# Attention value matmuls issued as a run instead of one by one between other matmuls

## The edit

All tiles of a unit are now issued where the unit's turn comes, before the other work of that tick. The tables of ticks are the same, and so is the number of instructions.

```diff
-            def rest(fill):
-                for _ in fill:
-                    pass
-
             def step(p, att=True, nxt=True, nxt2=True, last=True, tail=True, prep=None):
-                fill = iter(())
                 for s in range(TICKS):
-
                     if last:
                         for k in due(PE_AT, "values", s + TICKS):
-                            rest(fill)
-                            fill = values(p + -1, k // UNITS, k % UNITS)
+                            for _ in values(p + -1, k // UNITS, k % UNITS):
+                                pass
                     if att:
                         for k in due(PE_AT, "values", s):
-                            rest(fill)
-                            fill = values(p, k // UNITS, k % UNITS)
+                            for _ in values(p, k // UNITS, k % UNITS):
+                                pass
                     for _ in tick(p, s, att, nxt, nxt2, last, tail, prep):
-                        next(fill, None)
-                rest(fill)
+                        pass
```

## The program it belongs to

```python
h = layernorm(x) * (1 + ca) + sa
q, k, v = (einsum('bxy,iyk->bxik', h, W).reshape(16, 4, 1024, 64) for W in (Wq, Wk, Wv))
wei = where(causal, einsum('hbqd,hbkd->hbqk', q, k) * 64 ** -0.5, -inf)
out = softmax(wei) @ v                      # the value matmuls
out = out.reshape(4, 1024, 1024) @ proj_w.T + proj_b
x = x + ga * out
h = layernorm(x) * (1 + cb) + sb
gate, up = fp4_linear(h, w_gate), fp4_linear(h, w_up)
x = x + gb * fp4_linear(silu(gate) * up, w_down)
```

## Baseline

| what | value |
|---|---|
| time, median of 3 (lowest to highest) | 1821.68 us (1820.12 to 1823.28) |
| the profiled execution: time; span | 1820.79 us; 1819.1 us |
| PE busy | 1703.8 us (94%) |
| DVE busy | 1383.6 us (76%) |
| ACT busy | 727.8 us (40%) |
| granted TensorE clock, mean | 0.966 |
| po L1153, 4608 instructions: PE busy | 664.2 us |
| wait of PE at L1117 for m_col of L868 | 14.5 us in total, 32 times, longest 1.3 us |
| PE busy of 300 us, window 1000:1300 | 297.86 us |
| ten instructions of L1153 in a row (five tiles) | first starts at 924.90 us, what follows them at 925.94 us |

### Profiler output for the unedited kernel

The page is one execution under the profiler, slowest core; times in us unless marked ns, Lnnn a source line. Parts: engine busy times, 40 slices in busy tenths (PEclk is TensorE's granted clock), DMA queues, the critical chain, the costliest instruction groups (busy, mean ns, idle before and its releaser), DMA issues.

```text
span 1819.1 us, 31921 instructions
## 1 busy us (share of the span) xinstructions
PE 1703.8 (94%) x11390; PEld 1529.0 (84%) x11390; DVE 1383.6 (76%) x3383; ACT 727.8 (40%) x1430; POOL 218.2 (12%) x521
## 2 busy tenths in 40 slices
PE   2479999999999999999999999999999999999984
PEld 1368888988989989888889898889898888898983
DVE  4666878778777787787878877878787778788764
ACT  2233444444444444443444444444444444444420
POOL 1001111111111111101111111011111110111000
PEclk7678999999999999999999999999999999999996
DMA  7113332333333323333323233233222332332210
GB/s 151 52 46 98 84 77 72 91 86 87 85 97 77 78 76 91 85 85 88 97 74 79 79 91 85 83 91 96 73 77 82 91 85 79 94 95 72 68 51 31
DMA packets 196310, 149.01 MB, mean 82 GB/s; under 512 B 154360, under 2 KB 168696, under 8 KB 194104
## 3 DMA queue, kind: packets, MB, share of 16 engines
q1 hardware_dynamic: 196152, 146.98, 31.1%
HBM read 75.17 MB, written 37.95 MB: 62 GB/s over the span
## 4 chain that ended last, share of the span: by engine, by line
PE 88%; DVE 6%; DMA 3%; issue 2%; SPq 1%; ACT 1%; POOL 0%; DVEq 0%; POOLq 0%; ACTq 0%
PE po L1153 23%; PE mx L1110 9%; PE sT L1131 8%; PE sT L1133 8%; PE pF L1058 6%; PE pS L1058 6%; PE pS L1060 5%; PE pF L1060 5%; PE pF L1062 5%; PE pS L1062 5%; PE pS L1087 3%; DVE mx L868 2%; PE pF L1173 1%; DMA area<-v_scr 1%; PE mx L1117 1%
## 5 line engine op out<-in xcount | busy, mean ns | idle before, releaser
L1153 PEld LDWEIGHTS po<-area 128*128 128x128 f32 x4608 | 696.4, 192 | 41.1 <-DMA area<-v_scr 3.8
L1153 PE MATMUL po<-area 128*128 128x65 f32 x4608 | 664.2, 259 | 3.1 <-DMA area<-v_scr 2.6
L689 ACT ACTIVATE area<-sT 128x512 f32<-128x512 f32 (+1 forms) x640 | 344.1, 555 | 404.4 <-PE sT L1133 402.8
L868 DVE CUSTOM_DVE_ANT_0 mx<-mx,mask_b 128x128 f32<-128x128 f32 (+7 forms) x512 | 389.7, 767 | 139.2 <-PE mx L1110 132.2
L1131 PE MATMUL sT<-q_st,k_st 128*128 128x512 f32 (+3 forms) x768 | 293.3, 388 | 2.0 <-DMA q_mx<-m_rows 1.8
L1133 PE MATMUL sT<-q_mx,k_one 65*128 65x512 f32 (+3 forms) x768 | 282.6, 376 | 0.0
L1110 PE MATMUL mx<-k_st,q_st 128*128 128x512 f32 (+3 forms) x768 | 272.7, 388 | 9.6 <-DVE m_col L868 9.1
L602 POOL TENSOR_SCALAR_AFFINE_SELECT area<-area 128x128 f32<-128x128 f32 (+1 forms) x384 | 133.5, 352 | 939.4 <-ACT area L689 939.2
L674 ACT COPY tok<-pS 128x512 f32<-128x512 f32 x192 | 112.2, 585 | 224.5 <-PE pS L1062 224.5
L1058 PE MATMUL pS<-w_hi,h_hi 128*128 128x512 f32 x384 | 172.1, 448 | 9.8 <-DVE q_st L858 5.5
L1110 PEld LDWEIGHTS mx<-k_st,q_st 128*128 128x128 f32 x768 | 144.2, 192 | 32.0 <-DVE m_col L868 17.0
(11 more groups left out here) (136 smaller groups left out, 2587.3 us busy)
## 6 DMA issues: line engine op xcount, KB each, us to landing
k_st<-k_st SPq DMA_DIRECT2D x32, 512.0 KB, 4.2
q_mx<-q_st SPq DMA_DIRECT2D x64, 256.0 KB, 4.8
v_scr<-tok SPq DMA_DIRECT2D x64, 256.0 KB, 2.1
area<-v_scr SPq DMA_DIRECT2D x64, 256.0 KB, 3.5
o_scr<-o_pos SPq DMA_DIRECT2D x128, 128.0 KB, 2.1
area<-o_scr SPq DMA_DIRECT2D x32, 512.0 KB, 3.2
rows<-mod_scr SPq DMA_DIRECT2D x32, 512.0 KB, 4.0
rows<-mod_scr SPq DMA_DIRECT2D x32, 256.0 KB, 4.3
```

What stands on the lines that cost most here:

```text
L689: a.activation(probs[:, k % SLOTS, 0:UCOLS[u]], sT[:, k % 2, 0:UCOLS[u]], ACT.Exp, scale=SCALE).then_inc(exp_ok, 1)
L868: v.tensor_tensor_reduce(src, src, mask_b[:, (NT - 1 - t) * P:], 1.0, -3e38, ALU.add, ALU.max, accum_out=m_col[:, g, t:t + 1]).then_inc(mx ...
L1153: last = mm(po[:, t % 4, :], probs[:, k % SLOTS, o + P * i:o + P * (i + 1)], v_pos[:, p.par, g, kt, :], start=(u in (0, 3) and i == 0), st ...
```

## On the chip

Change in run time: +2.7%.

The changed kernel takes 1871.14 us (median of four executions, 1864.66 to 1873.30) against 1821.26 us before, ratio 1.0268 with a 95% interval of 1.0256 to 1.0281. That is +49.9 us, where +29 us was forecast and 1866 us was the top of the range.

A forecast was written before the change was run, and what follows sets the result against it. TensorE was taken to bound the kernel (busy 297.86 of 300 us). Tile cost 2, transpose wait 19 and third-group wait 14 us made 35 us, lowered to +29 us: 1851 us, range 1828 to 1866 us.

The forecast's parts named there:

- The transpose of the maxima: At L1117, TensorE's wait of 0.45 us grows as the last maxima matmul ends three tiles later: 31 x 0.6 = 19 us.
- The third group of maxima: Its matmul, without the two tiles before it, waits 0.45 us for the first group's reduction: 31 x 0.45 = 14 us.
- The cost of a tile in either order: On TensorE, a tile costs 0.22 us between matmuls, 0.21 us in a run: -3 to +6 us overall, +2 us likeliest.
- The sum of these, 35 us: Whole kernel: tile cost 2 us, transpose wait 19 us and third-group wait 14 us add to 35 us.
- taking 6 us off: From the 35 us sum a little was taken off, as VectorE and the later order may absorb some: forecast +29 us.
- the second wait: The wait before the third group of maxima for the first group's reduction, forecast at 0.45 us, 14 us in all.

## Afterwards

### Why the prediction was wrong

**The main cause, which was seen.** Issued as a run, three of the twenty units put tiles ahead of matmuls that VectorE was waiting for, and took them out of the time in which TensorE then waits for VectorE. With those three units as runs and the other seventeen drawn tile by tile as before, the kernel took 1858.11 us against 1822.14 us before, 36.0 of the 49.9 us of loss, with the whole growth of the pipeline's step (52.07 to 53.23 us). With all twenty units as runs but two of these runs moved behind the matmuls in question, it took 1818.76 us, less than the 1821.5 us of before. The run itself is nearly free at full clock; its place is what costs. The longer step is 32 us of the loss in the trace (28 steps); the rest, some 17 us, goes with stretches at half clock, which the prediction left out.

**The transpose of the maxima.** It was said that the last maxima matmul ends three tiles later, 0.6 us in each of 31 pairs, 19 us. The wait grew from 0.42 to 0.95 us in a step, and from 14.5 to 29.7 us in total: the mechanism was right and the size close. With this unit alone as a run the kernel lost 21.4 us, 0.53 us of wait in a step and 0.16 us because its four tiles and the matmuls and transposes around them take 1.59 us instead of 1.43 us in that order.

**The third group of maxima.** It was said that without two tiles inside it would wait some 0.45 us for the first reduction, 14 us. With these units alone as runs the kernel lost 12.7 us and its step grew by 0.47 us. Right. The trace calls only 0.28 us of it idle, since the modelled end of the matmul before covers the rest; the distance from start to start tells the cost.

**The cost of a tile in either order.** It was put at +2 us, between -3 and +6 us. With all units as runs and neither wait, the step was 0.20 us shorter while a wait of 0.42 us was gone, so runs cost about 0.2 us in a step, 6 us. It was at the top of its bounds. Most of it, 0.16 us a step, is the cost in the unit at the transpose named above; the seventeen other units added nothing that could be seen (53.23 us a step without their runs, 53.22 us with them).

**The sum of these, 35 us, was about right.** The changed kernel's median step is 1.15 us longer: 28 steps of that are 32 us, and 31 would be 36 us. How much the first three lost can't be read, as the clock changes in them.

**The step that failed: the clock was left out.** The prediction's sum had no term for the granted clock. In the trace after, five of 28 steps have a stretch of 3.4 us at 1.2 GHz, 1.5 us each, 8 us in all; a second trace of the same kernel has four, in other steps. And the end of the span, behind the last transpose of xs (the layer-normalized rows of x), took 159.0 us instead of 149.5 us, with TensorE busy for 15 us at a mean granted clock of 0.54 and two more stretches of 3.4 us. That is some 17 us of the 49.9 us. With the last pairs drawn tile by tile again, and the rest changed, the end took 151.3 us and the kernel 1862.47 us against 1822.14 us before. So the end is worth about 8 us by the traces, the loss being 40.3 instead of 49.9 us. No row of the kernel before showed a clock under 1.00 between 160 and 1770 us, so nothing gave the term a size. It should still have widened the range upward, since the forecast itself put two longer gaps into every step.

**What the runs showed in its place.** In four traces (the changed kernel twice, with its last pairs drawn tile by tile, and with only the three units as runs) there are 21 stretches of 3.4 us at half clock with TensorE fully busy, 17 of them in the 28 steps. Each begins 2.1 to 2.4 us behind the transpose of the maxima, which had waited 0.95 us, and in two of the 21, in the last steps, 1.16 and 1.17 us. The long stretch of the end begins some 1.5 us behind a score matmul that had waited 0.84 us for a DMA; before, this wait was 0.48 us and the clock stayed at 1.00. So half clock came behind a wait each time. That the longer wait is what causes the long stretch of the end was not tested by itself: drawing the last tiles one by one changed the wait and the order together.

**A smaller miss: taking 6 us off.** The forecast allowed for VectorE and the later order to absorb some of the 35 us. Nothing was there to absorb it. VectorE was idle for 0.99 us before its last reduction, so each step was late by all that TensorE was late, and TensorE had no other idle time in which a wait could vanish.

The Trainium skill, "TensorE: Matmul & The Clock Gate", section "A second HAM failure mode: psum-queue depth-cycling", tells of a kernel that cycles through the banks of PSUM (the memory that TensorE writes to), and whose frequent short idle times between groups of matmuls let the clock move to and fro between its two levels. The traces here agree that short idle times can go with it: in the ten microseconds before each of the 21 stretches TensorE was idle once, for 0.95 to 1.17 us.

**What stays open.** In the 28 steps, the two longer waits each alone brought no stretch at half clock, though the one at the transpose was 0.95 us there too; both together brought one, and both together with all units as runs four to seven. Each of these counts is from one trace, or two, and the executions of the changed kernel differ by 9.3 us among themselves (1864.05 to 1873.30 us). So it is shown that the stretches follow the wait at the transpose and keep to no fixed place. That the second wait has a part is not shown, one stretch against none being too few, and neither is what decides in which step: in the three traces that have several, the long steps begin 54.7, some 215 or some 321 us apart, that is one, four or six steps, which points to a regular cause and not to chance.

### What to carry to other kernels

When work is moved between two matmuls, look at what reads the result of the first and what the second waits for: filler that leaves a time in which the engine must wait costs its full length, once in every turn of the pipeline, and filler put ahead of a matmul that an idle engine waits for costs it again. Read from the timeline whether that engine stood idle before its reduction; if it did, nothing absorbs the delay. On a TensorE that is 99% busy, add to the price of new gaps a term for the clock (here some 17 of 50 us), and let the range reach up to it.

### What the runs showed of the hardware

- Stretches of 3.4 us at 1.2 GHz came in some steps of the changed kernel, though TensorE was busy for 389.94 of 400 us (window 300:700) and fully busy in the stretches themselves. The only idle times listed in such a step are 0.95 us, 2.1 to 2.4 us before the stretch, and 0.28 us, some 15 us earlier.
- In the last steps all three traces in which every unit was a run to the end (the changed kernel twice, and the one with two runs moved) show a fully busy TensorE at half clock for nearly 14 us: 15 us at a mean of 0.54 in the changed kernel, and 20 us at 0.66 in the one with two runs moved, whose end took 154.5 us. With the tiles drawn one by one in those steps the ends took 148.8 to 151.3 us, and no such stretch is in them.
- A float32 tile of 65 columns (two weight loads and two matmuls) costs 0.21 to 0.22 us whether it stands in a run or between 512-column matmuls: twelve tiles from 933.34 to 935.97 us in the changed kernel are 0.219 us each, and before, a 512-column matmul took 0.45 us from start to start with a tile behind it and 0.23 us without. The Trainium skill, "TensorE: Matmul & The Clock Gate", section "LDWEIGHTS (loading the stationary operand)", gives the time of a load as its columns over 1.2, so 107 ns for 128 columns and, as an estimate, 0.21 us for the two loads of a tile; the runs of tiles agree. Between transposes a tile was cheaper than that, 0.17 us from 923.71 to 923.88 us before, which is where the run loses some of its time.
